# A state-space mixer's first stage: where TensorE makes the gate projections

### Which function is being tuned?

```python
xz = x @ W_in.T                                  # 2 x 512 columns
xp, z = jnp.split(xz, 2, axis=-1)                # input half, gate half
u = silu(causal_depthwise_conv(xp, conv_w) + conv_b)
x_dbl = u @ W_x.T
dlt, Bm, Cm = jnp.split(x_dbl, [16, 32], axis=-1)
delta = softplus(dlt @ W_dt.T + b_dt)            # the step
...                                              # later stages: the scan
y = y * silu(z)
```

### Which lines change?

The gate projections of chunk 0 move into the prologue. Those of chunk c+1 are made inside `delta_of(c)`, one after each step matmul, instead of at the start of the next iteration. Only PE's program differs.

```diff
-                def project(c, half):
-
-                    for n in range(ND):
-                        if half == 0:
-                            pe.wait_ge(z_ready, c * ND + (n + 1))
-                        else:
-                            pe.wait_ge(xp_ready, c * ND + (n + 1))
...
-                def delta_of(c):
+                def project(c, half, n):
+
+                    if half == 0:
+                        pe.wait_ge(z_ready, c * ND + (n + 1))
+                    else:
+                        pe.wait_ge(xp_ready, c * ND + (n + 1))
+                    at = (half * ND + n) * P
+                    for k in range(KD):
+                        mm = nc.tensor.matmul(p_proj[n][:], w_in[:, k, at:at + P],
+                                              xT[:, k, bass.ds(c * TC, TC)], start=k == 0, stop=k == KD - 1)
+                    mm.then_inc(proj_ready, 1)
+
+                def delta_of(c, last):
                     pe.wait_ge(dlt_ready, PRIMED + c)
                     pe.wait_ge(bc_ready, PRIMED + c)
                     for k in range(ND):
...
                         pe.wait_ge(relu_ready, c * ND + (d + 1))
                         nc.tensor.matmul(p_dt[d % 2][:], w_dt[:, d * P:(d + 1) * P], dlt[:],
                                          start=True, stop=True).then_inc(dt_ready, 1)
+                        if not last:
+                            project(c + 1, 1, d)
 
                 pe.wait_ge(loaded, 16 * LOADS)
-                project(0, 0)
+                for half in range(2):
+                    for n in range(ND):
+                        project(0, half, n)
                 with pe.Fori(0, NC - 1) as c:
-                    project(c, 1)
                     pe.wait_ge(rest_loaded, 16)
-                    project(c + 1, 0)
-                    delta_of(c)
-                project(NC - 1, 1)
-                delta_of(NC - 1)
+                    for n in range(ND):
+                        project(c + 1, 0, n)
+                    delta_of(c, False)
+                delta_of(NC - 1, True)
```

### Where does the old version spend its time?

The page is one execution under the profiler, slowest core; times in us unless marked ns, Lnnn a source line. Parts: engine busy times, 40 slices in busy tenths (PEclk is TensorE's granted clock), DMA queues, the critical chain, the costliest instruction groups (busy, mean ns, idle before and its releaser), DMA issues. The chain is left out here.

```text
span 3621.5 us, 47244 instructions
## 1 busy us (share of the span) xinstructions
PE 3063.9 (85%) x14616; PEld 1367.4 (38%) x14617; DVE 2655.2 (73%) x4941; ACT 2037.6 (56%) x4072; POOL 1012.3 (28%) x860
## 2 busy tenths in 40 slices
PE   8857777777777689899999999999999997729993
PEld 3324343443344555222333333333333322616662
DVE  6758888888886547888889888988876764623335
ACT  6766656656563124566777777677777765202221
POOL 0008777887775115200011000210000103240003
PEclk9868898988888899999999999999999999759997
DMA  4253332433332316200010001100000001541113
GB/s 154 107 157 90 105 94 73 102 94 106 99 76 83 102 54 184 57 13 7 13 41 20 13 7 33 29 12 13 16 7 2 3 4 47 205 157 32 33 33 102
DMA packets 176442, 233.33 MB, mean 64 GB/s; under 512 B 34946, under 2 KB 112004, under 8 KB 175860
## 3 DMA queue, kind: packets, MB, share of 16 engines
q1 hardware_dynamic: 169732, 208.97, 20.2%
q0 software_dynamic: 6512, 21.89, 1.7%
HBM read 156.76 MB, written 73.66 MB: 64 GB/s over the span
## 5 line engine op out<-in xcount | busy, mean ns | idle before, releaser
L1513 ACT ACTIVATE xt<-s_p 128x512 f32<-128x512 f32 (+3 forms) x2304 | 1115.0, 582 | 481.1 <-PE s_p L1409 479.4
L1535 DVE TENSOR_REDUCE s_mx<-s_p 128x1 f32<-128x512 f32 x1792 | 1096.2, 679 | 169.1 <-PE s_p L1398 168.8
L1398 PE MATMUL s_p<-s_ks,s_qs 96*128 96x512 bf16 (+3 forms) x2304 | 821.8, 365 | 36.2 <-DVE s_mx L1535 27.8
L1409 PE MATMUL s_p<-s_qs,s_ks 99*128 99x512 bf16 (+3 forms) x2304 | 820.5, 365 | 20.4 <-ACT xt L1513 11.0
L487 POOL TENSOR_TENSOR s_hC<-s_h,s_rep_c 128x2048 f32<-128x2048 f32 x128 | 579.6, 4533 | 204.7 <-DVE s_h L603 204.6
L649 PE MATMUL s_p_y<-s_hC,ident 128*128 128x512 f32 x1024 | 521.4, 630 | 39.3 <-POOL s_hC L487 39.3
L1364 POOL TENSOR_SCALAR_AFFINE_SELECT xt<-xt 128x128 f32<-128x128 f32 x512 | 150.8, 294 | 1443.9 <-ACT xt L1513 1418.2
L1428 PE MATMUL s_p_oT<-xt,s_v 128*17 128x512 f32 (+3 forms) x4608 | 515.6, 564 | 0.0
L1398 PEld LDWEIGHTS s_p<-s_ks,s_qs 96*128 96x128 bf16 x2304 | 223.0, 97 | 526.9 <-DVE s_mx L1535 301.3
L603 DVE TENSOR_TENSOR_SCAN s_h<-s_dA,s_state,s_p_op 128x512 f32<-128x512 f32 x256 | 322.6, 1275 | 76.5 <-PE s_p_op L636 59.6
L1409 PEld LDWEIGHTS s_p<-s_qs,s_ks 99*128 99x128 bf16 x2304 | 222.1, 97 | 343.3 <-ACT xt L1513 233.8
(11 more groups left out here) (225 smaller groups left out, 2923.0 us busy)
## 6 DMA issues: line engine op xcount, KB each, us to landing
s_rep_c<-bc SPq DMA_DIRECT2D x32, 1024.0 KB, 8.8
s_rep_b<-bc SPq DMA_DIRECT2D x16, 1024.0 KB, 8.8
qk<-s_ks SPq DMA_DIRECT2D x66, 128.0 KB
sz<-s_sz SPq DMA_DIRECT2D x32, 256.0 KB, 2.4
u<-s_u SPq DMA_DIRECT2D x32, 256.0 KB, 2.7
delta<-s_delta SPq DMA_DIRECT2D x32, 256.0 KB, 2.0
s_delta<-delta SPq DMA_DIRECT2D x32, 256.0 KB, 3.0
s_u<-u SPq DMA_DIRECT2D x32, 256.0 KB, 3.5
```

Of the source, the lines that this page charges most:

```text
L1398: mm = nc.tensor.matmul(p[:, 0:w], qs[0:SR, q_slot(ph), hh * TC + i * P:hh * TC + (i + 1) * P], ks[0:SR, k_slot(G, kc), hh * TC:hh * TC + ...
L1409: nc.tensor.matmul(p_2[k % R2B][:, off:TC], ks[0:SR + 3, k_slot(G, g), hh * TC + x * P:hh * TC + (x + 1) * P], qs[0:SR + 3, q_slot(ph), hh ...
L1513: nc.scalar.activation(pt[j % RPQ][:, hh, off:TC], p_2[k % R2B][:, off:TC], ACT.Exp, scale=DH ** -0.5).then_inc(exp_ready, 1)
L1535: nc.vector.reduce_max(mx[:, ph % 2, hh * 4 + i, kc:kc + 1], p_1[n % R1B][:, 0:w], AXX).then_inc(s1_taken, 1)
```

### How long did it take before?

| | |
|---|---|
| median of 3 runs | 3620.12 us (3619.97 to 3624.29) |
| profiled execution | 3623.26 us, span 3621.5 us, mean granted clock 0.922 |
| busy over the span | PE 85%, DVE 73%, ACT 56%, POOL 28% |
| busy in 90 to 120 us, in the first stage | PE 26.05, DVE 22.89, ACT 22.54 of 30 us; granted clock 0.89 |
| first matmul of the stage | 9.41 us from the span's start |

### What happened to the run time?

Change in run time: +0.56%.

| | before | after |
|---|---|---|
| median | 3621.18 us (5 runs, 3619.97 to 3624.29) | 3643.10 us (5 runs, 3636.19 to 3644.66) |
| ratio | | 1.0056, interval 1.0042 to 1.0070 |
| profiled execution | 3623.26 us, span 3621.5 | 3636.19 us, span 3634.5 |
| first instruction of the second stage (`state` cleared) | 241.50 us | 264.14 us |

The kernel is slower by 22 us. The first stage ends 22.64 us later, which is the whole loss. The profiled execution after is the shortest of its five; its span grew by only 13.0 us because the later stages, whose code is unchanged, happened to take less in it than in the profiled execution before.

What follows compares the result with a forecast made beforehand. A PE and ScalarE loop of 27.44 us a chunk bounds the mixer's first stage. Six loops losing 1.9 us (11.4) plus 1.2 for the first make about 12 us, less some overlap: 3631 us, range 3621 to 3639.

Steps and rivals of the forecast that it cites:

- The gain: Ahead of p_x: the four input projections queue behind the gate projections; the change ends this, saving 1.3 us a chunk.
- The steps' delay: Between step matmuls: a projection after each makes the fourth step's eviction start near 100.4 instead of 99.22, losing 1.2 us.
- The low clock: At the input projections: after about 5.7 us idle, PE runs about 4 us at half rate, losing 2.0 us.
- the forecast's 29.3 us a chunk: First-stage loop: 27.44 - 1.3 + 1.2 + 2.0 = 29.3 us, 1.9 more than before, paid by six loops.
- The smaller terms: Ends of the first stage: the first loop, after the unchanged prologue, pays only 1.2 us; six others pay 1.9.
- The other side: First-stage loop: clock holds while idle and ScalarE absorbs later steps; six loops regain 1.3 us each, 3612 us; faster 0.10.
- the clock alone holding: First-stage loop: without the half-rate loss, the 1.3 us gain and the step delay cancel, about 3620 us; same 0.22.
- the clock holding and ScalarE absorbing the later steps: First-stage loop: neither price is paid, six loops give back 1.3 us each, 3612 us; faster 0.10.

### Why the forecast had the direction right and the time wrong

The change put one gate projection behind each step matmul. The forecast was 3631 us, at most 3639, against 3620 before; the measured median is 3643.1, 22 us more than before. The first stage alone accounts for it: the next stage starts 22.64 us later, 30.65 us a chunk instead of 27.44.

**The main cause.** Gate projections between the step matmuls make ScalarE wait for the third and fourth step, so that it comes to the fourth 2.4 us a chunk later. And they leave PE with nothing to do for 5.46 us afterwards, so that the input projections, which everything of the next chunk hangs on, start at the low clock, which costs 1.8 us a chunk. Against these 4.2 us stand 1.0 gained. The clock did not fall more than before: it was granted at 0.89 in 60 to 90 us in both kernels, but the low stretch moved from the gate projections onto the input projections. With all but one of the projections moved out from between the steps and nothing else changed, the kernel took 3621.75 us and was level with the one before (ratio 0.9995, interval 0.9984 to 1.0006).

**The gain, over-sized, and not the order's alone.** The forecast said that the four input projections of a chunk queued 1.3 us behind the gate projections and that the change would end this. The queue does end: with PE kept busy by matmuls that nobody reads, and the clock so held, the stretch from the first SiLU's end to `p_x` fell from 8.18 to 7.20 us, a gain of 1.0. The forecast had taken 16 passes at 0.43 us, 6.88; they need 7.06 until `p_x` begins, since there is a change of weights there as well (128 columns to 48), and they begin 0.14 us after the SiLU's end. But the forecast did not ask why there was a queue: it read the slow fourth step, and not what followed from it for the gates. In the kernel before the fourth step's two passes took 2.00 us (97.11 to 99.11) and the first gate passes 0.86 each, until about 102.4. At 0.43 us a pass the 16 gate passes from 99.11 would have ended near 106.0, ahead of the SiLU's end at 106.42. By this estimate the low clock made the whole queue, and holding the clock in the kernel before would have ended it without the change; no run tried that.

**The steps' delay, the term that was mis-sized.** This is the step that failed. The forecast put the fourth step's eviction (ScalarE's abs, the first to read its bank) 1.2 us later, from the passes alone, with nothing for the changes of weights. From the first step to that abs the changed kernel takes 10.05 us instead of 7.68, 2.4 later. The missing half is six changes between 16-row and 128-row weights ahead of the fourth step's eviction, 0.19 us each. With the steps padded to 128 rows the same stretch took 8.88 us, just the 8.86 that follows from the forecast's passes (100.4 - 91.54). The Trainium skill says in TensorEngine Tiling (Array Packing), section Tiling Modes: "Changing tiling mode (not just tile) drains the TensorE". No row here shows whether going from 16 to 128 rows is such a change of mode; if it is, the trace agrees, with 0.19 us at each, gone once all operands had the same shape.

**The low clock, right in its cause and near in size, but not a number to add.** The forecast said that an idle stretch of about 5.7 us would leave the input projections at half rate and cost 2.0. PE idled 5.46 us, the first passes took 0.86 us instead of 0.43, and with PE kept busy by matmuls that nobody reads the chunk fell from 30.7 to 28.89 us, so the clock cost 1.8. The Trainium skill's TensorE: Matmul & The Clock Gate, section HAM oscillation, describes the like for bursts of matmuls that wait for DMA: each burst starts throttled, again and again. The rows agree for a wait for ScalarE, in every chunk of the loop. But with the steps padded and the clock left to fall, the low stretch grew from 3.6 to 5.9 us and took back all of the 1.2 us saved: 3644.3 us, after an idle stretch of 5.65 us. So that 2.0 came near was in part luck. The gaps are worth their 1.17 us only where the clock holds (28.89 against 27.72 us a chunk). So the forecast's 29.3 us a chunk would have been missed even without the gaps: with the steps padded it was 30.4 to 30.7.

**The sum, as measured.** With the steps padded, one projection left between them and PE kept busy the chunk is 26.45 us. All projections between the steps add 1.27 (27.72), the gaps 1.17 (28.89), the low clock 1.8 (30.7). The kernel before stands at 27.3 to 27.6 for the same chunks. The order in which the costs are put back matters, as the padded kernel shows: without the gaps the clock takes 3.0 (27.72 to 30.7).

**The smaller terms.** The forecast gave the first of the seven loops only 1.2 us; it lost 2.45 (31.63 against 29.18), the step delay in full. It put the last chunk at nothing, where `p_x` found PE idle for 6.07 us: 0.9 more from the last first SiLU to the next stage (27.22 against 26.34).

**The other side.** The case that the clock holds through the idle stretch did not occur. For the clock alone holding the forecast had gain and delay cancel, at about 3620 us; with PE kept busy and the clock at 1.00 it was 3633.76, 0.4% above the kernel before, mostly for the gaps again. The 3612 us of the clock holding and ScalarE absorbing the later steps was near to what the kernel with all three edits reached, 3615.82, but only with matmuls added, steps padded and the gates moved again.

### What carries over to other kernels?

Work put into an engine's wait is free only if nothing behind it is late for its consumer. So price each insertion by how much later the next instruction lets its consumer go, and count a change of operand shape on TensorE before and after it (0.19 us each here). Then look at the hole that the moved work leaves, since TensorE came out of a hole of 5.5 us at the low clock, and ask which matmuls come first after it. The low clock cost 1.8 us a chunk where it met the input projections; where a longer stretch of it lay over steps and gate projections, it and the two gaps left between the steps cost 1.0 together. A queue can itself be the low clock's work, so look at the length of the passes in it. Costs around a falling clock did not add here, so settle each with the clock held.

### What was not expected of the hardware?

A change between 16-row and 128-row float32 weights cost 0.19 us of TensorE, with the loads 0.76 us apart instead of 0.24, and padding the 16 rows with zeros removed it: from a step's start to the next projection's it was 1.05 us with 16 rows (97.47 to 98.52) and 0.86 with 128 (100.84 to 101.70).

The clock fell once a chunk also in a kernel where PE had only one gap of 0.82 us in the chunk (one projection left between the steps, nothing else changed; granted clock 0.83), and in the kernel before, where no gap was over 1.98 us. In the first of these the projection at 95.59 us took 2.65 us for four passes, and the low level lasted until about 107. In the kernel with padded steps, added matmuls and the same order it stayed at 1.00. Which of the two, the padding or the added matmuls, held it there was not separated. What decides when the clock comes back, 3.6 us after the restart in one kernel and 5.9 in another with an idle stretch of almost the same length (5.46 and 5.65 us), also stays open. The chunks of both settle at the same 30.71 us.
